# The scan of a two-layer block: where VectorE adds a gated expert block, and how the lanes' denominators are applied

### What does this kernel compute?

```python
def _combine(left, right, W):
    q, k = left.reshape(B, T, LANES, hd), right.reshape(B, T, LANES, hd)
    v = ((left + right) @ W).reshape(B, T, LANES, hd)
    att = softmax(einsum('btld,btmd->btlm', q, k) * hd ** -0.5)
    z = einsum('btlm,btmd->btld', att, v)
    denom = (1.0 + arange(LANES))[None, None, :, None]
    return left + (_rms_norm(z) / denom).reshape(B, T, C)

# _pscan2: d = 1, 2, 4, ... 256: x = _combine(x shifted by d tokens, x, W)   (9 levels)

h = relu(einsum('nd,edh->neh', x_flat, w1) + b1)
y = einsum('neh,eho->neo', h, w2) + b2
out_flat = einsum('ne,neo->no', dense_gate, y)
```

### What does the change do?

VectorE's `expert_sum` moves one slot later: in slot n it adds the block that TensorE's slot n-1 produced, right behind that slot's `products`. The lanes' denominators 1 to 4 are no longer multiplied in by GpSimd (`rms_factor`); ScalarE takes the logarithm in four instructions, one per lane, each with the square of the denominator in its scale, and the exponential writes the factor that `scale_z` reads.

```diff
             def scale_z(k, b):
                 pool.wait_ge(s("zr_done"), k + 1)
+                pool.wait_ge(s("xtok_done"), B + k)
...
                 if before2:
-                    rms_factor(k - 2, (b - 2) % B)
                     scale_z(k - 2, (b - 2) % B)
                     new_state(k - 2, (b - 2) % B)
...
             def rsqrt(k, b):
                 act.wait_ge(s("zms_done"), k + 1)
-                a.activation(z_ln[:, b % 2], z_ms[:, b % 2], ACT.Ln, scale=1.0 / LD).then_inc(s("zln_done"), 1)
-                act.wait_ge(s("zln_done"), k + 1)
-                a.activation(z_rs[:, b % 2], z_ln[:, b % 2], ACT.Exp, scale=-0.5).then_inc(s("zrs_done"), 1)
+                for lane in range(LANES):
+                    a.activation(z_ln[:, b % 2, :, lane], z_ms[:, b % 2, :, lane], ACT.Ln,
+                                 scale=float((1 + lane) ** 2) / LD).then_inc(s("zln_done"), 1)
+                act.wait_ge(s("zln_done"), LANES * (k + 1))
+                a.activation(z_r[:, b % 2], z_ln[:, b % 2], ACT.Exp, scale=-0.5).then_inc(s("zr_done"), 1)
...
                 if this:
                     products(k, b)
+                if summed:
+                    expert_sum(*summed)
+                if this:
                     scores(k, b)
                     score_max(k, b)
                     softmax_shift(k, b)
-                if summed:
-                    expert_sum(*summed)
                 if this:
                     exp_sum(k, b)
                     mix_values(k, b)
...
-            for lev in range(LEVELS - 1):
-                for j in range(B):
-                    slot(lev * B + (j + 1), (j + 1) % B, summed=(lev, j))
+            for n in range(1, E1 * B + 1):
+                slot(n, n % B, summed=divmod(n - 2, B) if n >= 2 else None)
             for k in range(1, B):
-                slot((LEVELS - 1) * B + k, k)
+                slot((LEVELS - 1) * B + k, k, summed=(E1 - 1, B - 1) if k == 1 else None)
```

More of the change, by code:

```diff
@@ L122, in build @@
         ones = sb("ones", [P, P])
-        inv_lane = sb("inv_lane", [P, TB, LANES])
         x = sb("x", [P, NT, P])
@@ L246, in build @@
         z_ln = sb("z_ln", [P, 2, TB, LANES])
-        z_rs = sb("z_rs", [P, 2, TB, LANES])
         z_r = sb("z_r", [P, 2, TB, LANES])
@@ L279, in build @@
             "left_tok_cp sum_done prod_done last_prod score_done smax_done ssub_done sexp_done ssum_done v_mm "
-            "mix_done mix2_done z_done zsq_done zms_done zln_done zrs_done "
+            "mix_done mix2_done z_done zsq_done zms_done zln_done "
             "zr_done zn_done xtok_done ffn_up ffn_relu ffn_down ffn_gated ffn_acc qT_mm v1_mm "
@@ L288, in build @@
         LD_ATTN, LD_L1 = 16 * 3, 16 * 5
-        IDENT_READY, CONSTS = 3, 10
+        IDENT_READY, CONSTS = 3, 6
         @block.sync
@@ L360, in _ @@
             g.tensor_copy(ident_bf[:], ident[:]).then_inc(cdone, 1)
-            for lane in range(LANES):
-                g.memset(inv_lane[:, :, lane:lane + 1], 1.0 / (1 + lane)).then_inc(cdone, 1)
             sel = s("sel_done")
@@ L515, in add_lanes @@
                                 ALU.add).then_inc(s("z_done"), 1)
-            def rms_factor(k, b):
-                pool.wait_ge(s("zrs_done"), k + 1)
-                g.tensor_tensor(z_r[:, b % 2], z_rs[:, b % 2], inv_lane[:], ALU.mult).then_inc(s("zr_done"), 1)
             def scale_z(k, b):
                 pool.wait_ge(s("zr_done"), k + 1)
+                pool.wait_ge(s("xtok_done"), B + k)
                 g.tensor_tensor(zn[:].rearrange("p j (l d) -> p j l d", l=LANES),
```

### Where does the old version spend its time?

The page is one execution under the profiler, slowest core; times in us unless marked ns, Lnnn a source line. Parts: engine busy times, 40 slices in busy tenths (PEclk is TensorE's granted clock), DMA queues, the critical chain, the costliest instruction groups (busy, mean ns, idle before and its releaser), DMA issues.

```text
span 687.8 us, 8686 instructions
## 1 busy us (share of the span) xinstructions
PE 561.7 (82%) x2918; PEld 444.9 (65%) x2918; DVE 477.1 (69%) x857; ACT 287.0 (42%) x683; POOL 387.3 (56%) x366
## 2 busy tenths in 40 slices
PE   4979999999999968698686868788687786878665
PEld 4756566566666557587575757677576676757544
DVE  7567868768757558985767676765856756676795
ACT  3422422423422531564545454444534454454324
POOL 6910100310325633698677777677775776767784
PEclk9999999999999968899999999879979997897876
DMA  8320000000000010001101010111010010000102
GB/s 268 94 101 2 0 1 0 1 16 1 0 17 1 0 36 10 16 32 33 29 17 46 16 47 16 31 31 31 17 43 20 16 47 15 17 31 16 31 1 61
DMA packets 16600, 20.80 MB, mean 30 GB/s; under 512 B 2344, under 2 KB 10160, under 8 KB 16428
## 3 DMA queue, kind: packets, MB, share of 16 engines
q1 hardware_dynamic: 16556, 20.26, 9.9%
HBM read 9.76 MB, written 1.05 MB: 16 GB/s over the span
## 4 chain that ended last, share of the span: by engine, by line
PE 57%; DVE 22%; issue 10%; ACT 9%; POOL 1%; DMA 0%; ACTq 0%; DVEq 0%; POOLq 0%
PE bank L568 56%; DVE shared L1464 7%; ACT bank L1110 4%; DVE z_ms L1453 3%; ACT shared L1074 3%; PE bank L571 2%; DVE bank L1439 1%; ACT z_ln L1094 1%; DVE ssum L1457 1%; DVE shared L1298 1%; DVE shared L1433 1%; DVE shared L1303 1%; DVE shared L1221 1%; DVE shared L1409 0%; DMA x<-in_x 0%
## 5 line engine op out<-in xcount | busy, mean ns | idle before, releaser
L568 PE MATMUL bank<-w,shared 128*128 128x128 f32 x1024 | 150.3, 316 | 0.2
L568 PEld LDWEIGHTS bank<-w,shared 128*128 128x128 f32 x1024 | 145.8, 231 | 4.7 <-ACT shared L1101 4.6
L506 POOL TENSOR_TENSOR shared<-shared 128x1024 f32<-128x1024 f32 x36 | 85.0, 2361 | 110.2 <-DVE shared L1464 110.2
L568 PE MATMUL bank<-xnT_lo,wgu_hi 128*128 128x512 f32 x264 | 121.2, 459 | 9.6 <-ACT shared L1101 7.8
L568 PE MATMUL bank<-polar_x,shared 128*128 128x128 f32 x288 | 52.9, 340 | 79.1 <-ACT shared L1074 78.7
L568 PE MATMUL bank<-xnT_hi,wgu_lo 128*128 128x512 f32 x264 | 105.7, 400 | 0.0
L568 PEld LDWEIGHTS bank<-polar_x,shared 128*128 128x128 f32 x288 | 44.7, 237 | 94.1 <-ACT shared L1074 94.1
L568 PE MATMUL bank<-xnT_hi,wgu_hi 128*128 128x512 f32 x264 | 105.0, 398 | 0.0
L1473 DVE TENSOR_TENSOR shared<-shared,bank 128x512 f32<-128x512 f32 x28 | 19.3, 688 | 110.7 <-ACT bank L1110 110.7
L568 PE MATMUL bank<-shared 128*128 128x512 f32 (+3 forms) x280 | 89.6, 440 | 2.0 <-ACT shared L952 1.2
L1464 DVE TENSOR_TENSOR shared<-shared,bank 128x2048 f32<-128x2048 f32 x36 | 82.0, 2278 | 4.7 <-PE bank L568 4.7
(11 more groups left out here) (177 smaller groups left out, 826.0 us busy)
## 6 DMA issues: line engine op xcount, KB each, us to landing
w<-in_w SPq DMA_DIRECT2D x8, 256.0 KB, 3.1
shared<-in_w SPq DMA_DIRECT2D x1, 2048.0 KB, 8.8
left_tok<-state_ext SPq DMA_DIRECT2D x16, 128.0 KB
left_tok<-state_ext SPq DMA_DIRECT2D x8, 192.0 KB
shared<-in_wd SPq DMA_DIRECT2D x1, 1088.0 KB, 12.6
x<-in_x SPq DMA_DIRECT2D x4, 256.0 KB, 3.7
out<-x SPq DMA_DIRECT2D x4, 256.0 KB, 2.3
left_tok<-state_ext SPq DMA_DIRECT2D x4, 254.0 KB
```

What stands on the lines that cost most here:

```text
L506: g.tensor_tensor(mix2[:, b % 2].rearrange("p j l m d -> p (j l) (m d)"), mix[:, b % 2, :, :, 0:2].rearrange("p j l m d -> p (j l) (m d)") ...
L568: return nc.tensor.matmul(out, lhsT, rhs, start=start, stop=stop)
```

### What were the times without the change?

| what | value |
|---|---|
| median of three runs (lowest, highest) | 697.52 us (691.24, 699.67) |
| the profiled execution, and its span | 689.52 us, 687.8 us |
| busy: TensorE, VectorE, GpSimd, ScalarE | 82%, 69%, 56%, 42% of the span |
| mean granted TensorE clock | 0.909 of full speed |
| down products L568 (`bank<-w,shared`) | 1024 instructions, mean 316 ns |
| `expert_sum` L1473 on VectorE | 28 instructions, mean 688 ns, 110.7 us idle before them |
| ReLU L1101 on ScalarE (four per block) | 128 instructions, mean 699 ns |
| `gated` L1110 into the bank on ScalarE | 112 instructions, mean 341 ns |

### What was predicted before the run?

After the cut, the loop between TensorE and ScalarE was to bound a slot at 9.5 us, plus 0.3 us for the clock: 9.8 us. A gain of 2.26 x 28 = 63 us gave 634 us, range 614 to 658.

### Faster or slower?

Run time went down by 14.6%.

| | before | after |
|---|---|---|
| median (lowest, highest), runs of one session | 696.17 us (691.24, 699.67) | 593.87 us (592.81, 595.31) |
| ratio, 95% interval | | 0.8536, 0.8477 to 0.8595 |
| profiled execution, its span | 689.52 us, 687.8 us | 595.31 us, 593.6 us |

The change saves 102 us. The forecast had the direction and the kind of cause, but its range began at 614 us.

What follows compares the result with a forecast made beforehand.

Steps and rivals of the forecast that it cites:

- The main cause: In the 28 slots adding an expert block, one loop through TensorE, ScalarE and VectorE sets 12.06 us; the change cuts it.
- the sum for a slot after the cut: Per slot, the remaining TensorE and ScalarE pieces make 9.5 us, plus 0.3 us for the clock: 9.8 us.
- 0.3 us a slot for a lowered clock: Allowance added to each slot for TensorE's clock being partly at its lower level, though shorter gaps should help it.
- The 4.20 us for the down products: TensorE's down products in each slot, taken at 4.20 us from the trace before.
- the loop between TensorE and ScalarE: What is left per slot after the cut: down products, gating, four ReLUs, roots, copy, three extra logarithms; 9.5 us.
- four ReLUs: ScalarE's four ReLUs in each slot's remaining loop, at about 0.65 us each.
- roots, copy and three more logarithms: ScalarE's part of each slot's loop: 1.0 us for roots and copy, at most 0.6 us for the extra logarithms.
- GpSimd's relief: Taking the denominators' multiplication off GpSimd, said to gain nothing because GpSimd isn't on the chain.
- The counter-case: Down products' wait for the late addition, with a lower clock, costs TensorE the whole 2.3 us a slot: about 700 us.

### Why was the prediction right in its direction and wrong in its size?

**The main cause was named rightly.** The prediction said that the old place of the addition, ahead of VectorE's `exp_sum`, closed a loop through TensorE, ScalarE and VectorE, and that the change cuts it. With the addition moved alone the kernel took 601.55 us against 693.88 us before; with the denominators alone it took 689.43 us. So the move is 92 of about 100 us. In the trace of the changed kernel the 110.7 us that VectorE idled before the addition are gone, and the slot fell from 12.06 to 8.56 us.

**The clock was the first mis-sized term.** The step that failed is the sum for a slot after the cut: 9.8 us were forecast, 8.56 us were measured. The prediction saw that the values took 2.08 us behind one gap and 1.16 us behind another, and then still added 0.3 us a slot for a lowered clock. But the low clock stood in the old slot and not in the new one. TensorE's granted clock in the scan was 0.88 before, when it idled 2.67 us a slot, and is 0.99 after, where 0.33 us is left; 1.00 is the upper of the two levels, 2.4 GHz. The 4.20 us for the down products held some of the low clock as well: their stretch had a granted clock of 0.89, and at the full clock the same 32 matmuls take 3.84 us. The kernel before with nine useless matmuls a slot in that gap, and nothing else changed, had a clock of 0.99, slots of 10.90 us and 665.42 us in all. So about 12.06 - 10.90 = 1.16 us of the 3.50 us saved per slot are clock, which came as a result of the shorter gap. The trace before holds this number: the clock differs from slot to slot there, and a slot at 1.00 takes 10.90 us (the additions at 480.89 and 491.79 us), one at 0.75 takes 13.55 us (504.32 and 517.87 us). The Trainium skill ("Perfetto Trace Analysis", section "Matmul Optimizations") says that the engine scales its power with its use and that matmuls should therefore run back to back; the two traces agree as far as the granted clock shows it, with 0.88 and 0.99.

**The durations in the sum were the second.** The prediction rightly said that the loop between TensorE and ScalarE is what is left, and added durations to 9.5 us for it. Read from start to start, the loop of the changed kernel is 8.56 us:

| piece | forecast | measured |
|---|---|---|
| down products, to the start of the gating | 4.20 | 411.79 - 407.86 = 3.93 |
| gating, to the start of the ReLUs | 1.11 | 412.81 - 411.79 = 1.02 |
| four ReLUs | 4 x 0.65 = 2.60 | (413.94 - 412.81) + (416.42 - 415.10) = 2.45 |
| roots, copy and three more logarithms | 1.0 + 0.6 = 1.60 | 415.10 - 413.94 = 1.16 |
| added for the clock | 0.3 | 0 |
| slot | 9.8 | 8.56 |

Each activation starts before the one ahead of it has ended: four gatings of 0.341 us take 1.11 us, so each overlaps the next by (4 x 0.341 - 1.11) / 3 = 0.085 us, and four logarithms take 0.53 us in all, where one took 0.21 us, so the three more cost about 0.3 us and not 0.6 us. The Trainium skill ("ScalarE: Activation LUTs", section "What ACT_TABLE_LOAD costs") gives about 93 ns for this overlap, and the trace agrees. The 1.24 us of error, in 28 slots, are 35 us, and nearly all of the miss of 40 us between 634 and 593.87 us.

**Rows that would have set the size were in the trace before and were not read.** The first expert's block needs no addition, so the first slots of the kernel before run without the wait. The values and the down products on TensorE in two of them in a row, with the granted clock at 1.00:

```profile
300.57 1.16 PE L568 MATMUL bank<-polar_x,shared 128*128 128x128 f32 x8
301.73 3.84 PE L568 MATMUL bank<-w,shared 128*128 128x128 f32 x32
...
308.84 1.16 PE L568 MATMUL bank<-polar_x,shared 128*128 128x128 f32 x8
310.01 3.84 PE L568 MATMUL bank<-w,shared 128*128 128x128 f32 x32
```

From start to start that is 8.27 us: the loop between TensorE and ScalarE with the single logarithm, its overlaps in it and at the full clock. Even with the 0.6 us that the prediction allowed for three more logarithms it gives 8.87 us, against the 9.8 us that were forecast. They cost 0.29 us: from the first logarithm to the copy it is 0.40 us there (299.55 to 299.95 us) and 0.69 us in the changed kernel (413.94 to 414.63 us). And 8.27 + 0.29 = 8.56 us is the slot that the changed kernel has.

**That GpSimd's relief gains nothing was wrong.** The prediction read it from the old chain, where GpSimd idled. Once the loop is cut, GpSimd is the next bound: with the addition moved alone the slot was 8.86 us, VectorE waited 0.45 us of it for GpSimd, and the whole took 601.55 us. Without the multiplication by the denominators it is 8.56 us and 593.87 us (in another session, where the kernel before was at 696.17 and not at 693.88 us). The three logarithms that replace it cost ScalarE about 0.3 us on its own loop, which takes 8.56 us with them. In the trace after, GpSimd runs back to back at about 8.55 us a slot, but between 310 and 560 us no engine waits for it; which of the two would bind if the other were shortened was not tried.

**The counter-case did not come up.** It was that the down products would wait for the late addition. Between 310 and 560 us of the changed kernel TensorE shows no wait for VectorE. With the addition 2.8 us further back in the slot it waited 5.2 us in all, and the kernel took 598.97 us.

So a slot goes, in the order in which the kernels were compared, from 12.06 us to 10.90 us by the full clock, to 8.86 us when the addition leaves the loop and GpSimd is the bound, and to 8.56 us when GpSimd loses one instruction.

### What carries over to other kernels?

Before you add up what a cut loop leaves, look in the same trace for slots that lack the wait already; their distance from start to start contains the overlaps. Take it from an engine of the loop, in slots that carry all of its work, at the granted clock that you expect. Add loops by starts, not by durations, and charge a lowered TensorE clock to the gap that comes with it, so that it goes when the gap goes. Judge a second part of a change (here the denominators) against the loop that the first part leaves: alone it gave 0.6%, behind the move about 1.3% (601.55 to 593.87 us).

### What did the runs show of the hardware?

Useless matmuls can pay: nine a slot in an idle gap made the old kernel 4.1% faster (693.88 to 665.42 us), since the granted clock rose from 0.88 to 0.99.

The clock can also alternate from slot to slot under the same work. In the kernel before, slots took 10.90 us at 1.00 and up to 13.55 us at 0.75. With the denominators alone changed, slots of 12.71 us at 0.86 and 11.18 us at 1.00 took turns, and that hid an increase of 0.3 us on the chain: a time near the old one did not mean that the chain was as short as the old one. Slots at the same clock, 10.90 and 11.18 us, showed it.
